# Attention units on one core: row tiles and sums in another order at a unit's edge, stacks cut at 256 columns, ScalarE tables loaded by hand

## The chip, the cores and the metric

The kernel runs on one core of a Trainium2 chip. The metric is the device time in microseconds (us) of one execution; every time below is in us unless a unit stands beside it. The time before the change is 2617.32, the median of three runs (2615.89 to 2617.87).

## The reference

One block of a network: a mixture-of-experts layer, attention, and a second mixture-of-experts layer, each added to its input (the two expert layers with a factor of 0.5). Only the attention is touched here. It works on 8 sequences of 512 rows and 512 columns with 16 heads of 32 columns, a bias that grows linearly along the keys, and a causal mask:

```python
qkv = x @ Wqkv.T + b_qkv
scores = jnp.einsum('bqhd,bkhd->bhqk', q, k) * scale
scores = scores + bias[None, :, None, :]
scores = jnp.where(causal[None, None, :, :], scores, -1000000000.0)
p = jax.nn.softmax(scores, axis=-1)
ctx = jnp.einsum('bhqk,bkhd->bqhd', p, v).reshape(B, S, D)
return ctx @ Wout.T + b_out
```

`x` is the layer norm of the rows. All is in 32-bit floats.

## The kernel before

Three stages follow one another: routing and the first expert layer, attention (`attend`), the second expert layer. In attention one sequence is a batch, and a batch is four **units**; unit u is a group of four heads (`HG`) of one sequence, and `g` (0 to 3) is its place in the batch. The loop runs seven batches, the last one stands alone. The order of work on each engine is written out by hand; engines meet through semaphores, and each engine takes its own instructions strictly in the order written.

A 32-bit product is made of three matmuls of high and low halves: q, k and v (`project`, `values`, L1100) and the output (`output`, L1100) are each twelve matmuls of 512 columns, in four chunks of three.

Work on one unit is spread over three. While unit u runs, its scores are turned into probabilities, the row maxima of unit u+1 are found, and q and k of unit u+2 are made:

- **q and k** of unit u+2: the q product stands at the edge ahead of unit u's scores, the four k chunks stand behind score tiles 0, 1, 3 and 5 (`K_AT`). ScalarE adds the bias and writes the high half (`high`, L1266), VectorE writes the low half (`low`, L1409), q first and then k. With k's low half the semaphore `s_qh` is raised.
- **Stacks** (`stacks`, SP's queue, L939 and L942): SP waits for `s_qh` and copies the halves of q and k from `qk3` into `stq` and `stk`, where a head's rows lie one above the other so that one matmul forms the whole three-part product. Columns 0 to 383 go first (`LATE = S - P`), eight transfers of 96 rows and two of the bias, and raise `s_stk`; columns 384 to 511 follow in ten more and raise `s_stl`. Each part first waits until the unit that used the place has read it (`s_b`).
- **Row tiles** (`scores_row`, L1127): sixteen matmuls of unit u+1, queries in rows, of 128, 256, 384 and 512 columns, four of each. Tile 0 waits for `s_stk`, tile 12 for `s_stl`. VectorE masks each and takes its maximum (`maximum`, L1420). `psa` holds two tiles, so tile i waits for the maximum of tile i-2. The table `A_AT` says behind which score tile they stand.
- **Maxima**: `turn_maxima` (L1133) turns the 16 columns of maxima, VectorE splits them (`negated`) and frees the bank; ScalarE's queue sends the high and the low rows into `stq` (`maxima`, L1307), which raises `s_mr`.
- **Score tiles** (L1188, L1190): sixteen pairs of matmuls of unit u, keys in rows, with bias and maxima already inside, numbered `n`; they wait for `s_mr`. ScalarE takes each exponential (`probability`, L1291).
- **Context** (L1155) in four parts (`kt`) behind score tiles 6, 10, 14 and at the end; GpSimd adds the probabilities over keys (L1025), and `sums` (L1165) adds over the partitions. ScalarE inverts the sums with a logarithm and an exponential (`inverse_sums`, L1298 and L1300), VectorE multiplies (`normalise`, L1445), GpSimd splits (L1009, L1011). ScalarE's table of functions is loaded before each of the two (ACT_TABLE_LOAD), since the compiler puts one wherever the function changes.

Where g is 1, the next sequence's rows are turned (`turn_x`), and `rows_high` and `row_low` split them. Behind the fourth unit stand the values of the next sequence (four times twelve matmuls), the sums, and the output (the same).

A **unit's edge** is the stretch on TensorE from the last score tile of one unit to score tile 0 of the next: the last context, the first q chunk, the sums of the unit before, three q chunks.

`psw` has two banks that all products, sums, transposes and maxima take in turn; the list in `uses` gives their order, and `take` waits until the bank's last content is read.

Of the kernel before, what the change touches and what calls it, by code (L numbers as in the profile page):

```python
# [21 lines left out]
P = 128  # L22
# [16 lines left out]
DC = D // P  # L39
# [61 lines left out]
def route(nc, tb, const_d, idx_d, wk_d, x_d, x1_d, xn_d):  # L101

    with ExitStack() as c:
# [47 lines left out]
        with nc.Block() as block:  # L151
# [140 lines left out]
            def _(a):  # L292
                a.wait_ge(s_half, 1)
# [84 lines left out]
def moe(nc, tb, name, w_d, xn_d, x_d):  # L378

    with ExitStack() as c:  # L380
# [50 lines left out]
        with nc.Block() as block:  # L431
# [182 lines left out]
            def _(a):  # L614
                new = [a.alloc_register(f"{name}_new_a{r}") for r in range(NS)]
# [161 lines left out]
def attend(nc, tb, d):  # L777
# [7 lines left out]
    STK = 16 * (2 * HG + 2)  # L785
# [10 lines left out]
    ROW_AT, LOW_AT = {5: 0, 6: 1, 8: 2, 9: 3}, {12: 0, 13: 1, 14: 2, 15: 3}  # L796
    RY = TB

    def uses(last):

        found = []
        for g in range(NG):
            if g:
                found += [("s", g - 1)]
            if not (last and g >= 2):
                found += [("q", g), ("k", g)]
            if g == 1 and not last:
                found += [("x", t) for t in range(TB)]
            if not (last and g == 3):
                found += [("m", g)]  # L810
        if not last:
# [46 lines left out]
    with ExitStack() as c:  # L858
# [60 lines left out]
        with nc.Block() as block:  # L919
            @block.sync  # L920
            def _(sp):
# [7 lines left out]
                def stacks(u, g4):  # L929

                    slot = (g4 % 2) * HG
                    sp.wait_ge(s_qh, u + 1)
                    for done, cols, told in ((12, slice(0, LATE), s_stk), (16, slice(LATE, S), s_stl)):
                        if not below(u, 2):
                            sp.wait_ge(s_b, u * 16 - (32 - done))
                        for j in range(HG):
                            rows = slice(j * HD, (j + 1) * HD)
                            for n, to in enumerate((stq, stk)):
                                sp.dma_start(raw(to[0:3 * HD, slot + j, cols]), raw(qk3[rows, n, :, cols])  # L939
                                             ).then_inc(told, 16)  # L940
                        for r in range(2):
                            sp.dma_start(raw(stk[3 * HD + r:3 * HD + r + 1, slot:slot + HG, cols]),  # L942
                                         raw(bias_r[g4 * HG:(g4 + 1) * HG, r, cols])).then_inc(told, 16)
# [11 lines left out]
                def batch(b):  # L955
                    last = whole(b)
                    for g in range(NG):
                        if g == 0 and not last:
                            load_x(b + 1)
                        if not (last and g >= 2):  # L960
                            stacks(b * NG + (g + 2), (g + 2) % NG)
                        if g == 1:
                            residual(b)
# [18 lines left out]
                sp.wait_ge(s_c, 8)  # L982
                stacks(0, 0)
# [14 lines left out]
            def _(g):  # L998
# [80 lines left out]
                g.wait_ge(s_rows, 64)  # L1079
# [7 lines left out]
            def _(pe):  # L1087
# [29 lines left out]
                def scores_row(u, slot, *tiles):  # L1117

                    for i in tiles:
# [3 lines left out]
                        if t == TB - 1 and i % HG == 0:  # L1123
                            pe.wait_ge(s_stl, u * STK + STK)
# [44 lines left out]
                def attention(bk, b, g, p_on, a_on, x_on):  # L1169

                    u = b * NG + g
                    if p_on:
                        out = take(bk, "q", g)
                        if g == 2:
                            pe.wait_ge(s_wfd, bk.read("x", TB - 1)[1])
                        project(out, (g + 2) % NG, 0, (0,))
                    if g:
                        sums(bk, u - 1, g - 1)
                    if p_on:
                        project(out, (g + 2) % NG, 0, range(1, DC)).then_inc(s_w, 1)  # L1180
# [3 lines left out]
                    for kt in range(TB):  # L1184
                        for j in range(HG):
# [6 lines left out]
                            if a_on and n in A_AT:  # L1192
                                scores_row(u + 1, (g + 1) % 2, *A_AT[n])
# [11 lines left out]
                            if a_on and n == (15 if x_on else 14):  # L1205
                                turn_maxima(bk, u + 1, g, (g + 1) % 2)
                    context(u, g, TB - 1)

                def batch(b):
# [3 lines left out]
                    if not last:  # L1213
                        values(bk, (0,))
                    sums(bk, b * NG + NG - 1, NG - 1)
# [14 lines left out]
                pe.wait_ge(s_rows, 64)  # L1230
# [27 lines left out]
            def _(a):  # L1258
# [43 lines left out]
                def maxima(u, slot):  # L1302

                    a.wait_ge(s_mh, u * 2 + 2)
                    for r, m in enumerate((mh, ml)):
# [23 lines left out]

                bk = Bank(None)  # L1330
# [32 lines left out]
                maxima(0, 0)  # L1363
# [7 lines left out]
            def _(v):  # L1371
# [100 lines left out]
                def batch(b):  # L1472
                    last, bk = whole(b) and b == B - 1, Bank(b)
                    for g in range(NG):
                        u = b * NG + g
                        for i in range(HG * TB):
                            if not (last and g == 3):
                                maximum(u + 1, (g + 1) % 2, i)
                            if i == 5 and g:
                                normalise(u - 1, g - 1)  # L1480
                            if i in (9, 12) and not (last and g >= 2):
# [9 lines left out]
                        if not (last and g == 3):  # L1491
                            negated(bk, u + 1, g)
                        if g == NG - 1:
# [46 lines left out]
def macaron(nc, x, idx, wk, w, wqkv, bqk, bvo, wout, const, bias, out):  # L1540
    with ExitStack() as c:
# [8 lines left out]
        d = {"wqkv": wqkv, "bqk": bqk, "bvo": bvo, "wout": wout, "bias": bias, "x1": x1, "x2": out, "xn": xn}  # L1550
# [64 lines left out]
```

## Time and profile before

| | |
|---|---|
| median of three runs | 2617.32 |
| the profiled execution | 2619.76, its span 2618.0 |
| attention, seven batches | 768.11 of the span |
| attention, the last batch up to its output | 82.89 |
| TensorE busy over the span | 2390.5 (91%) |
| ScalarE, VectorE, GpSimd busy | 1513.7, 1320.6, 1323.3 |
| ScalarE's table loads in attention | 71, of 1283 ns each |

All of the profile is of one execution, and times in it count from the span's start. A timeline row gives start, duration, engine, line, operation, output and inputs and, in brackets, how long the engine sat idle before it and what ended that. Durations of matmuls overlap, since they are pipelined: what one costs in a row of equals is the distance between starts. The granted clock is a share of TensorE's full speed: 1.00 is 2.4 GHz, 0.50 is 1.2 GHz.

### The profile page before, as it was taken

The page shows a single profiled execution, that of the slowest core. Times are in us where ns is not written, and L with a number is a line of the kernel's source. Part 1 is how long each engine was busy: PE and PEld are TensorE (multiplying, and loading weights), DVE is VectorE, ACT ScalarE, POOL GpSimd, SP SyncE. Part 2 cuts the span into 40 slices and gives each one's busy share as a digit, 9 for nine tenths or more (in the row PEclk, how much of TensorE's full clock was granted, in tenths as well). Part 3 has the DMA queues.
Part 4 walks back from the last instruction along what each step waited for, and adds up shares of the span by engine and source line. Part 5 has one row for each costly group of instructions (what it writes and reads, how often), then busy time and mean ns, then how long its engine had stood idle before and what let it go on. Part 6 is the DMA issues. An engine that isn't in the chain of part 4 may idle for free. (4 is left out here: it accounts for less than half of the span.)

```text
span 2618.0 us, 66109 instructions
## 1 busy us (share of the span) xinstructions
PE 2390.5 (91%) x12293; PEld 1811.4 (69%) x12294; DVE 1320.6 (50%) x3649; ACT 1513.7 (58%) x3761; POOL 1323.3 (51%) x1292
## 2 busy tenths in 40 slices
PE   0699999999999689998999989994999999999998
PEld 0588888888888455565655656552788888888886
DVE  8655555555533444545445454452555555555432
ACT  5666666666655335445454454542666666666654
POOL 3256555555555215344453444544465555556554
PEclk9899999999999789999999999986999999999999
DMA  8677777777720234333333333331687777878500
GB/s 303 206 191 172 187 177 176 182 182 194 178 32 0 75 97 103 97 102 90 97 101 91 104 94 97 90 98 67 158 193 192 171 172 181 191 176 195 115 0 0
DMA packets 180757, 348.81 MB, mean 133 GB/s; under 512 B 46695, under 2 KB 97767, under 8 KB 179538
## 3 DMA queue, kind: packets, MB, share of 16 engines
q0 software_dynamic: 75968, 148.61, 26.8%
q1 hardware_dynamic: 93456, 189.91, 24.8%
q10 hardware_dynamic: 11266, 9.61, 1.3%
q14 instruction: 51, 0.42, 0.1%
q8 instruction: 16, 0.26, 0.0%
HBM read 227.68 MB, written 117.44 MB: 132 GB/s over the span
## 5 line engine op out<-in xcount | busy, mean ns | idle before, releaser
L564 PE MATMUL f_psg<-f_wh,f_xh 128*128 x1272 | 531.2, 418 | 5.4 <-DVE f_idle L725 5.3
L564 PE MATMUL f_psg<-f_wh,f_xl 128*128 x1272 | 501.0, 394 | 0.0
L564 PE MATMUL f_psg<-f_wl,f_xh 128*128 x1272 | 498.2, 392 | 0.0
L507 POOL DMA_INDIRECT f_xg<-xn_rows,f_it x318 | 353.3, 1111 | 176.0 <-issue 71.1
L515 POOL DMA_INDIRECT x_rows<-f_ob,f_it x159 | 252.9, 1591 | 259.8 <-ACT f_ob L661 122.3
L515 POOL DMA_INDIRECT out<-f_ob,f_it x159 | 253.9, 1597 | 256.7 <-ACT f_ob L661 120.3
L1420 DVE CUSTOM_DVE_ANT_0 a_psa<-a_psa,cst 128x384 f32<-128x384 f32 (+3 forms) x512 | 247.6, 504 | 248.5 <-PE a_psa L1127 238.6
L661 ACT ACTIVATE f_ob<-f_pso,f_wcol 128x512 f32<-128x512 f32 x318 | 219.4, 690 | 190.8 <-PE f_pso L578 190.5
L1291 ACT ACTIVATE a_pt<-a_psb 128x256 f32<-128x256 f32 (+3 forms) x512 | 213.7, 438 | 198.5 <-PE a_psb L1190 193.3
L1025 POOL TENSOR_TENSOR a_pt<-a_pt 128x256 f32<-128x256 f32 (+2 forms) x384 | 267.0, 732 | 100.4 <-PE a_psc L1155 95.1
L732 DVE TENSOR_TENSOR f_xl<-f_psx,f_xh 128x512 fp32r<-128x512 f32 x318 | 220.0, 692 | 130.8 <-ACT f_xh L642 130.8
L743 DVE TENSOR_TENSOR f_hl<-f_psh,f_hh 128x256 fp32r<-128x256 f32 x318 | 135.1, 425 | 297.6 <-ACT f_hh L668 296.9
L564 PEld LDWEIGHTS f_psg<-f_wh,f_xl 128*128 128x128 f32 x1272 | 239.7, 188 | 57.0
L564 PEld LDWEIGHTS f_psg<-f_wh,f_xh 128*128 128x128 f32 x1272 | 240.6, 189 | 48.7 <-issue 6.9
L564 PEld LDWEIGHTS f_psg<-f_wl,f_xh 128*128 128x128 f32 x1272 | 242.1, 190 | 44.2
L719 DVE TENSOR_TENSOR f_wl<-f_wraw,f_wh 128x768 f32 x256 | 245.4, 960 | 41.9 <-issue 25.1
L578 PE MATMUL f_pso<-f_wh,f_hh 128*128 x636 | 251.2, 395 | 3.2 <-issue 3.2
L578 PE MATMUL f_pso<-f_wl,f_hh 128*128 x636 | 253.0, 398 | 0.0
L578 PE MATMUL f_pso<-f_wh,f_hl 128*128 x636 | 251.3, 395 | 0.0
L629 ACT ACTIVATE f_wh<-f_wraw 128x768 f32 x256 | 215.3, 842 | 50.1 <-DMA f_wraw<-w_in 48.2
L649 ACT ACTIVATE f_sg<-f_psg 128x256 f32<-128x256 f32 x318 | 122.2, 384 | 200.1 <-PE f_psg L564 200.1
L549 PE MATMUL f_psx<-cst,f_xg 128*128 128x128 f32 x1272 | 192.5, 274 | 33.1 <-DMA f_xg<-xn_rows,f_it 33.1
(198 smaller groups left out, 4335.4 us busy)
## 6 DMA issues: line engine op xcount, KB each, us to landing
f_wraw<-w_in SPq DMA_DIRECT2D x128, 768.0 KB, 5.8
a_stq<-a_qk SPq DMA_DIRECT2D x128, 144.0 KB
a_stk<-a_qk SPq DMA_DIRECT2D x128, 144.0 KB
r_xt<-x_in SPq DMA_DIRECT2D x8, 1024.0 KB, 14.3
xn_rows<-r_xt SPq DMA_DIRECT2D x8, 1024.0 KB, 16.6
a_xt<-x_rows SPq DMA_DIRECT2D x8, 1024.0 KB, 5.3
a_x<-x_rows SPq DMA_DIRECT2D x8, 1024.0 KB, 5.6
out<-a_x POOLq DMA_DIRECT2D x8, 1024.0 KB, 4.9
```

The lines of the kernel that those rows point to most:

```text
L507: g.indirect_dma_start(xg[:, n % XB, :], None, xn_d, bass.IndirectOffsetOnAxis(it[:, n:n + 1], 0), bounds_check=tok_max, oob_is_err=False) ...
L515: g.indirect_dma_start(x_d, bass.IndirectOffsetOnAxis(it[:, n:n + 1], 0), ob[:, n % OB, :], None, bounds_check=tok_max, oob_is_err=False, ...
L549: mm = pe.transpose(psx[:, j, k * P:(k + 1) * P], xg[:, r, k * P:(k + 1) * P], ident)
L564: mm = pe.matmul(psg[:, j, :], x[:, j, k, :], w[:, cols], start=(k == 0 and n == 0), stop=(k == DC - 1 and n == 2))
L578: mm = pe.matmul(pso[:, j, :], h[:, j, k, :], w[:, cols], start=(k == 0 and n == 0), stop=(k == IC - 1 and n == 2))
L629: a.activation(wh[:, ds(at + q * QW, QW)], wraw[r][:, q * QW:(q + 1) * QW], ACT.Copy).then_inc(s_wh[q], 1)
L661: a.activation(ob[:, r, :], pso[:, j, :], ACT.Copy, scale=wcol[:, r:r + 1]).then_inc(s_ob, 1)
L719: ins = v.tensor_tensor(wl[:, cols], wraw[r][:, q * QW:(q + 1) * QW], wh[:, cols].bitcast(F32), ALU.subtract)
L732: v.tensor_tensor(xl[:, j, :, :], psx[:, j, :].rearrange("p (k n) -> p k n", k=DC), xh[:, j, :, :].bitcast(F32), ALU.subtract).then_inc(s_ ...
L1025: g.tensor_tensor(pt[0][:, j, kt * P:S], pt[0][:, j, kt * P:S], pt[kt][:, j, :], ALU.add).then_inc(s_z, 1)
L1291: a.activation(pt[kt][:, j, :], psb[:, n % 2, 0:S - kt * P], ACT.Exp).then_inc(s_e, 1)
L1420: v.tensor_tensor_reduce(psa[:, i % 2, 0:(t + 1) * P], psa[:, i % 2, 0:(t + 1) * P], causal[:, S - (t + 1) * P:S], 1.0, 3 * NEG, ALU.add, ...
```

## The change

- **Row tiles at the edge.** The q product is written chunk by chunk (`k`), and `EDGE` places row tiles of unit u+1 behind its chunks: six for g from 1 to 3 (tiles 0 and 1 behind the first chunk), two for g = 0 (behind the last). `A_AT` holds the rest, one table for g = 0 and one for the others. The maxima are turned behind score tile 13 in all units; where g is 1 they now come ahead of the last `turn_x`, in `uses` and in VectorE's order too.
- **The last context** leaves the end of its unit and stands behind the second q chunk of the next, right ahead of the sums; in the fourth unit, behind the first tile of values.
- **Stacks.** `LATE` is 256: both parts are 256 columns wide. The bias of both halves goes in one transfer a part, from a copy in HBM (`bhl`) that the prologue writes. Row tile 8 waits for the second part, where it was tile 12.
- **Maxima rows.** ScalarE's queue sends only the high row; the low row goes out on SP's queue between the two parts of the stacks (`maxima_low`).
- **VectorE and ScalarE.** `high` of k comes behind exponential 7 and not 8, `low` of q behind maximum 10 and not 9, `normalise` behind maximum 7 and not 5.
- **Tables.** Each stage loads one table by hand at its start: one with the logarithm and the exponential for attention.

```diff
-    STK = 16 * (2 * HG + 2)
+    STK = 16 * (2 * HG + 1)
...
-    LATE = S - P
-    A_AT = {0: (0, 1), 1: (2, 3), 2: (4, 5), 3: (6,), 4: (7,), 5: (8,), 6: (9,), 7: (10,), 8: (11,), 9: (12,),
-            10: (13,), 11: (14,), 12: (15,)}
+    LATE = S // 2
+    EDGE = {0: {3: (0, 1)}, 1: {0: (0, 1), 1: (2, 3), 2: (4,), 3: (5,)}}
...
+                def maxima_low(u, slot):
+                    sp.wait_ge(s_mh, u * 2 + 2)
+                    sp.dma_start(raw(stq[3 * HD + 3:3 * HD + 4, slot * HG:(slot + 1) * HG, :].rearrange(
+                        "a h (t q) -> a (h t) q", q=P)), raw(ml)).then_inc(s_mr, 16)
...
-                    for done, cols, told in ((12, slice(0, LATE), s_stk), (16, slice(LATE, S), s_stl)):
+                    for done, cols, told in ((8, slice(0, LATE), s_stk), (16, slice(LATE, S), s_stl)):
...
-                        for r in range(2):
-                            sp.dma_start(raw(stk[3 * HD + r:3 * HD + r + 1, slot:slot + HG, cols]),
-                                         raw(bias_r[g4 * HG:(g4 + 1) * HG, r, cols])).then_inc(told, 16)
+                        sp.dma_start(raw(stk[3 * HD:3 * HD + 2, slot:slot + HG, cols]),
+                                     d["bhl"][g4 * HG:(g4 + 1) * HG, :, cols].rearrange("h r n -> r h n")
+                                     ).then_inc(told, 16)
+                        if maxima_too and done == 8:
+                            maxima_low(u - 1, (g4 + 1) % 2)
...
+                sp.dma_start(d["bhl"], raw(bias_r)).then_inc(s_rows, 16)
+                sp.wait_ge(s_rows, 80)
                 stacks(0, 0)
...
-                        if t == TB - 1 and i % HG == 0:
+                        if t == TB // 2 and i % HG == 0:
                             pe.wait_ge(s_stl, u * STK + STK)
...
-                        project(out, (g + 2) % NG, 0, (0,))
-                    if g:
-                        sums(bk, u - 1, g - 1)
-                    if p_on:
-                        project(out, (g + 2) % NG, 0, range(1, DC)).then_inc(s_w, 1)
+                    for k in range(DC):
+                        if p_on:
+                            mm = project(out, (g + 2) % NG, 0, (k,))
+                        if p_on and k == DC - 1:
+                            mm.then_inc(s_w, 1)
+                        if a_on and k in EDGE[g > 0]:
+                            scores_row(u + 1, (g + 1) % 2, *EDGE[g > 0][k])
+                        if g and k == 1:
+                            context(u - 1, g - 1, TB - 1)
+                            sums(bk, u - 1, g - 1)
...
-                            if a_on and n == (15 if x_on else 14):
+                            if a_on and n == 13:
                                 turn_maxima(bk, u + 1, g, (g + 1) % 2)
-                    context(u, g, TB - 1)
...
-                            if n in (5, 8) and not (last and g >= 2):
+                            if n in (5, 7) and not (last and g >= 2):
                                 high(bk, u + 2, g, (g + 2) % NG, n // 7)
...
+                a.preload_act_table_set("natural_log_exp_and_others")
```

TensorE before, at the edge into a unit with g = 1, from the last context to row tile 0 (`a_psc` is the context or, with `cst`, L1165, the sums; `a_psw<-a_xth` the q chunks; `a_psa` the row tiles; `a_psb` the score tiles):

```order
L1155 MATMUL a_psc<-a_pt,a_vt 32x128 [waits a_e]
...
L1100 MATMUL a_psw<-a_xth,a_wqkv_h 128x512 [waits a_wfd]
L1100 MATMUL a_psw<-a_xtl,a_wqkv_h 128x512
L1100 MATMUL a_psw<-a_xth,a_wqkv_l 128x512
...
L1165 MATMUL a_psw<-a_pt,cst 32x512 [waits a_z]
...
L1188 MATMUL a_psb<-a_stq,a_stk 128x512 [waits a_e,a_mr]
L1190 MATMUL a_psb<-a_masks 128x128
L1122 ISA
L1126 ISA [waits a_stk]
L1127 MATMUL a_psa<-a_stk,a_stq 128x128 [waits a_am] x2
```

Afterwards, the same edge up to the sums:

```order
L1117 MATMUL a_psw<-a_xth,a_wqkv_h 128x512 [waits a_wfd]
L1117 MATMUL a_psw<-a_xtl,a_wqkv_h 128x512
L1117 MATMUL a_psw<-a_xth,a_wqkv_l 128x512
L1139 ISA
L1143 ISA [waits a_stk]
L1144 MATMUL a_psa<-a_stk,a_stq 128x128 [waits a_am] x2
...
L1144 MATMUL a_psa<-a_stk,a_stq 128x128 [waits a_am]
...
L1172 MATMUL a_psc<-a_pt,a_vt 32x128 [waits a_e]
...
L1182 MATMUL a_psw<-a_pt,cst 32x512 [waits a_z]
```

The wait for `a_stk` and the first row tiles moved from behind score tile 0 to behind the first q chunk, and the last context from ahead of that chunk to behind the second.

SP's queue before, at the seam between the two parts of a unit's stacks:

```order
L939 DMA a_stk<-a_qk 96x1x384
L939 DMA a_stq<-a_qk 96x1x384
L939 DMA a_stk<-a_qk 96x1x384
L942 DMA a_stk<-a_biases 1x4x384 x2
L935 REGISTER_ALU
L939 DMA a_stq<-a_qk 96x1x128 [waits a_b]
```

Afterwards, the same seam:

```order
L950 DMA a_stq<-a_qk 96x1x256
L950 DMA a_stk<-a_qk 96x1x256
L952 DMA a_stk<-bias_rows 2x4x256
L936 ISA
L937 DMA a_stq<-a_small 1x16x128 [waits a_mh]
L946 REGISTER_ALU
L950 DMA a_stq<-a_qk 96x1x256 [waits a_b]
```

One bias transfer stands where two stood, and the low row of the maxima, with its wait, has come in between the parts.

## Rows read from the trace of the kernel before

**Rows 1.** Busy time by stretch, the seven batches: us, each engine (instructions), PEclk, DMA, GB/s.
```profile
946.00:1714.11 768.11, 711.65 (x3961) 451.39 (x3961) 399.62 (x1310) 382.54 (x679) 357.08 (x476) 0.96 0.35 95
```

**Rows 2.** Busy time by stretch, the four units of the fifth batch, cut at score tile 0.
```profile
1386.43:1410.20 23.77, 21.07 (x114) 11.63 (x113) 14.25 (x51) 13.38 (x23) 13.85 (x21) 0.86 0.50 150
1410.20:1434.33 24.13, 21.70 (x130) 12.97 (x129) 15.40 (x47) 13.97 (x27) 10.51 (x14) 0.93 0.28 65
1434.33:1454.22 19.89, 18.24 (x115) 10.69 (x113) 10.63 (x39) 12.16 (x23) 10.19 (x14) 1.00 0.45 123
1454.22:1495.60 41.38, 40.35 (x211) 28.75 (x209) 17.01 (x52) 15.17 (x27) 17.08 (x20) 1.00 0.27 74
```

**Rows 3.** TensorE's waits in the seven batches: us in total, times, longest.
```profile
PE a_psa L1127 <- DVE a_mx L1420: 31.4, 62, 1.9
...
PE a_psw L1100 <- DVE a_free L1441: 6.7, 7, 1.0
```

**Rows 4.** TensorE alone by stretch, behind the first unit's last waits: busy, PEclk.
```profile
1402.00:1408.00 6.00, 5.63 (x31) 0.50 0.68 159
```

**Rows 5.** Timeline of TensorE, edge into the second unit: start, us, row, tile sizes.
```profile
1404.22 0.80 PE L1100 MATMUL a_psw<-a_xth,a_wqkv_h 128*128 128x512 f32 x1
...
1405.80 1.94 PE L1165 MATMUL a_psw<-a_pt,cst 128*32 128x512 f32 x8
```

**Rows 6.** Timeline of TensorE, third unit and the edge behind it.
```profile
1442.35 0.44 PE L1188 MATMUL a_psb<-a_stq,a_stk 100*128 100x384 f32 x1
...
1449.10 0.43 PE L1155 MATMUL a_psc<-a_pt,a_vt 128*32 128x128 f32 x8 [0.37 <-ACT a_pt L1291]
1449.46 0.50 PE L1100 MATMUL a_psw<-a_xth,a_wqkv_h 128*128 128x512 f32 x1
...
1451.04 1.06 PE L1165 MATMUL a_psw<-a_pt,cst 128*32 128x512 f32 x8 [0.61 <-POOL a_pt L1025]
...
1452.84 0.39 PE L1100 MATMUL a_psw<-a_xth,a_wqkv_h 128*128 128x512 f32 x1
...
1454.49 0.42 PE L1127 MATMUL a_psa<-a_stk,a_stq 98*128 98x128 f32 x2
```

**Rows 7.** Timeline of ScalarE, third unit and the edge behind it.
```profile
1442.90 0.94 ACT L1291 ACTIVATE a_pt<-a_psb 128x384 f32<-128x384 f32 x2 [0.85 <-PE a_psb L1190]
1443.74 1.11 ACT L1266 ACTIVATE a_qk<-a_psw,a_bqk 128x1024 fp32r<-128x1024 f32 x1
...
1452.79 1.28 ACT L1300 ACT_TABLE_LOAD   x1
1454.08 0.63 ACT L1300 ACTIVATE a_ct<-a_ct 128x512 f32<-128x512 f32 x1
1454.72 0.60 ACT L1291 ACTIVATE a_pt<-a_psb 128x512 f32<-128x512 f32 x1
```

**Rows 8.** Timeline of VectorE, third unit, the low half of k.
```profile
1445.27 0.75 DVE L1409 SCALAR_TENSOR_TENSOR a_qk<-a_psw,a_bqk,a_qk 128x512 fp32r<-128x512 f32 x1
```

**Rows 9.** Timeline of SP's queue, stacks issued in the first and the third unit.
```profile
1398.91 0.65 SPq L939 DMA_DIRECT2D a_stq<-a_qk  x1
...
1446.18 0.65 SPq L939 DMA_DIRECT2D a_stq<-a_qk  x1
...
1451.41 1.49 SPq L942 DMA_DIRECT2D a_stk<-a_biases  x2
1453.02 0.63 SPq L939 DMA_DIRECT2D a_stq<-a_qk  x1
```

**Rows 10.** Timeline of SP's queue, last batch, the bias rows of a first part.
```profile
1751.29 1.43 SPq L942 DMA_DIRECT2D a_stk<-a_biases  x2
```

**Rows 11.** Timeline of TensorE, last batch, row tile 0 behind those bias rows.
```profile
1754.07 0.69 PE L1127 MATMUL a_psa<-a_stk,a_stq 98*128 98x128 f32 x2 [0.42 <-DMA a_stk<-a_biases]
```

**Rows 12.** DMA issues by line: KB each, median us from issue to landing.
```profile
a_x<-wout_in SPq DMA_DIRECT2D x4, 256.0 KB, 3.4
```

**Rows 13.** Timeline of TensorE, last batch, the first output product.
```profile
1797.12 0.79 PE L1100 MATMUL a_psw<-a_wout_h,a_cth 128*128 128x512 f32 x1 [5.59 <-POOL a_ctl L1011]
```

More of the change, by code:

```diff
@@ L292, in _ @@
             def _(a):
+                a.preload_act_table_set("silu_and_others")
                 a.wait_ge(s_half, 1)
@@ L614, in _ @@
             def _(a):
+                a.preload_act_table_set("silu_and_others")
                 new = [a.alloc_register(f"{name}_new_a{r}") for r in range(NS)]
@@ L807, in uses @@
             if g == 1 and not last:
-                found += [("x", t) for t in range(TB)]
+                found += [("x", t) for t in range(TB - 1)]
             if not (last and g == 3):
                 found += [("m", g)]
+            if g == 1 and not last:
+                found += [("x", TB - 1)]
         if not last:
@@ L960, in batch @@
                         if not (last and g >= 2):
-                            stacks(b * NG + (g + 2), (g + 2) % NG)
+                            stacks(b * NG + (g + 2), (g + 2) % NG, True)
+                        elif g < 3:
+                            maxima_low(b * NG + g + 1, (g + 1) % 2)
                         if g == 1:
@@ L1191, in attention @@
                                       start=False, stop=True).then_inc(s_b, 1)
-                            if a_on and n in A_AT:
-                                scores_row(u + 1, (g + 1) % 2, *A_AT[n])
+                            if a_on and n in A_AT[g > 0]:
+                                scores_row(u + 1, (g + 1) % 2, *A_AT[g > 0][n])
                             if kt and j == 2:
@@ L1214, in batch @@
                         values(bk, (0,))
+                    context(b * NG + NG - 1, NG - 1, TB - 1)
                     sums(bk, b * NG + NG - 1, NG - 1)
@@ L1229, in _ @@
                 values(bk, range(TB))
-                pe.wait_ge(s_rows, 64)
+                pe.wait_ge(s_rows, 80)
                 for i in range(HG * TB):
@@ L1300, in inverse_sums, with maxima @@
                     a.activation(ct[:, :], ct[:, :], ACT.Exp, scale=-1.0).then_inc(s_rs, 1)
-                def maxima(u, slot):
-                    a.wait_ge(s_mh, u * 2 + 2)
-                    for r, m in enumerate((mh, ml)):
+                def maxima(u, slot, rows=(0,)):
+                    a.wait_ge(s_mh, u * 2 + (2 if 1 in rows else 1))
+                    for r, m in tuple(enumerate((mh, ml)))[:len(rows)]:
                         at = 3 * HD + 2 + r
@@ L1362, in _ @@
                 high(bk, 1, 1, 1, 1)
-                maxima(0, 0)
+                maxima(0, 0, (0, 1))
                 a.wait_ge(s_bo, 1)
@@ L1478, in batch @@
                                 maximum(u + 1, (g + 1) % 2, i)
-                            if i == 5 and g:
+                            if i == 7 and g:
                                 normalise(u - 1, g - 1)
-                            if i in (9, 12) and not (last and g >= 2):
+                            if i in (10, 12) and not (last and g >= 2):
                                 low(bk, u + 2, g, (g + 2) % NG, i // 12)
@@ L1492, in batch @@
                             negated(bk, u + 1, g)
+                        if g == 1 and not last:
+                            row_low(bk, b + 1, TB - 1)
                         if g == NG - 1:
@@ L1549, in macaron @@
         x1 = hbm("x1_rows", (T, D))
-        d = {"wqkv": wqkv, "bqk": bqk, "bvo": bvo, "wout": wout, "bias": bias, "x1": x1, "x2": out, "xn": xn}
+        d = {"bhl": hbm("bias_rows", (H, 2, S)), "wqkv": wqkv, "bqk": bqk, "bvo": bvo, "wout": wout, "bias": bias, "x1": x1, "x2": out, "xn": xn}
         route(nc, tb, const, idx, wk, x, x1, xn)
```

9 lines of the change are left out of this document (6 added, 3 removed).

## The prediction

> **What bounds the kernel now.** Times are microseconds; "score tile n" is the n-th of a unit's sixteen pairs at L1188/L1190, counted from 0, and "row tile" is a matmul of L1127. The change touches the attention stage only, so I read that stage first: seven batches of the loop, 768.11 of a span of 2618.0 [rows 1], and a last one. I cut one batch at the first score tile of each unit [rows 2]: 23.77, 24.13, 19.89 and 41.38, 109.17 in all. The reader should see three things there. TensorE is busy for 21.07 of 23.77 in the first unit, so there is little left but its own work; the granted clock is 0.86 and 0.93 of full in the first two units and 1.00 in the other two; and the third unit, with nearly the same work, is 4 shorter. So the loss sits at two unit edges, and it has two parts. The first is waits: TensorE waits 31.4 for VectorE's maxima, 62 times, up to 1.9 at once, and 6.7 for the bank that the maxima's read frees, once a batch [rows 3]. The second is what follows them: behind the first unit's last waits the clock is at 0.50 from 1402 to 1408 [rows 4], and at that level the eight sums matmuls at 1405.80 take 1.94 [rows 5] where they take 1.06 in the undisturbed edge at 1451.04 [rows 6].
>
> **Part one, the row tiles at the edge.** Six row tiles of unit u+1 move in front of score tile 0 (two where g is 0). VectorE sits idle there, so its maxima get a head start and the 31.4 and the 6.7 mostly go. But row tile 0 also carries the wait for the stacks, and that now stands behind the first three q matmuls. I follow that chain in the undisturbed third unit, which starts at 1434.33.
> - Score tile 7 starts at 1442.35, 8.02 into the unit [rows 6]. Afterwards ten row tiles before it become six, all but a wait shorter: I take 0.7 off (0.4 to 1.0), so 7.3.
> - Its exponential starts 0.55 later (1442.90) and takes about 0.45; then ScalarE splits k, 1.11 [rows 7] (afterwards straight behind tile 7, not 8). VectorE's low part takes 0.75 [rows 8], with 0.1 of hand-over, and SP starts 0.2 after it. Sum 0.55+0.45+1.11+0.85+0.2 = 3.15.
> - SP issues eight stack transfers from 1446.18 to 1451.41, 5.23 [rows 9]. They carry a third less afterwards, but issuing one of 384 columns takes 0.65 and one of 128 columns takes 0.63 (1453.02), so the number of issues sets this and not their size.
> - The bias rows come ninth. How long they need shows once: the pair issued at 1751.29, 1.43 long [rows 10], held row tile 0 until 1754.07 [rows 11], 2.0 after the second one's start. The new transfer comes from HBM, which this trace shows only for large ones: 3.4 for 256 KB [rows 12]. I take 2.0, as the 8 KB are far nearer the pair's 6 KB; 3.4 is the upper end.
>
> So row tile 0 can't start before 7.3+3.15+5.23+2.0 = 17.7 into the unit. TensorE gets there earlier: q stood at 15.13 (1449.46) [rows 6]; without the last context (0.43 and its wait of 0.37), four row tiles and a wait or two it is about 13.3, and with three matmuls of q about 14. **About 3.7 of new idle time per unit**, where there were 0.37 and 0.61.
>
> The Trainium skill ("DMA: Bandwidth & Descriptors", section "Latency and other measured facts") gives HBM's access latency as 0.2 on average and 2 at high load. By that page the landing would be an estimated 2.2 to 4.0, and the sum's edges up to 2.0 later each. No run here shows it yet.
>
> Behind tile 0 the rest of the edge must still run before score tile 0: three q chunks of 0.69 (two from 1452.84 to the next start, 1454.22), the sums 1.06, the moved context 0.43, six row tiles at about 0.15 (a pair is 0.42 with its overlap) [rows 6]: 4.45 at full clock. The units become:
> - third (now 19.89): 17.7+4.45 = 22.15, **+2.26**;
> - second (now 24.13): the same chain, 22.15, **-1.98**. Here TensorE comes late itself, since x's last low part now comes behind the maxima's split and the q product needs it: some 1.4 idle there and 0.8 for the stacks;
> - first (now 23.77): SP started 12.48 in (1398.91) [rows 9], since VectorE was behind; with the head start about 11.2, so 11.2+5.23+2.0+4.45 = 22.9, **-0.9**;
> - fourth (now 41.38): its next edge has values and output, so no stack is late; fewer tiles and waits, and the last context is behind 12 value matmuls: **-1.3**.
>
> Sum -1.9 a batch, -13 over seven, **if the clock holds**. I don't think it does. In the first unit the waits brought the clock to 0.50 for at least 6 [rows 4]; the new gap of 2.5 to 3.7 has no work in it at all. At the low level the edge's 4.45 become up to 8.1 (sums 1.94 for 1.06, a factor of 1.83); the first unit's edge shows 5.98 from q to the next start (1404.22 [rows 5] to 1410.20) where the third's has 4.76, of which 0.61 is a wait, so +1.8. I take 2.1 an edge, three edges, 6.3 a batch. That makes +4.4 a batch, +31 over seven.
>
> **Part two, the smaller edits.** The last context beside the sums takes away a 0.37 wait (counted above). The low maxima rows now go out on SP behind nine stack issues, at about 16.5 of the unit, and delay the second half of the stacks by one issue; score tile 0 needs them at 22, so that is covered. Row tile 8 now needs that second half: issued by about 22.9 and landed by 25, wanted at about 25; nothing to spare, price 0 to 1 a unit, taken as 0. The bias write in the prologue stands where SP waits for the first q and k anyway: 0, and 3.4 once if that wait were gone. The tables: 71 loads of 1.28 leave ScalarE. In the loop they hide: the exponential of the sums ends at 1454.71 and score tile 0's begins at 1454.72, when its scores have just arrived [rows 7]. Their cover ends only in the last batch, where TensorE waits 5.59 for sums, logarithm, table, exponential and split in turn [rows 13]: **-1.3, once**.
>
> The Trainium skill ("ScalarE: Activation LUTs", section "What ACT_TABLE_LOAD costs") puts a drain of 1.38 on top of the load. The trace differs: the load at 1452.79 ends at 1454.07 and the exponential starts at 1454.08 [rows 7], so the row decides.
>
> The last batch: its first two edges lose 2 to 3 and 1 to 2 by the same chain, its other two win 2 with the table: +3 in all.
>
> **Sum.** 31+3 = +34. The profiled execution took 2619.76 (1.8 around its span), so 2654; it stands 2.4 above the median 2617.32, so the forecast for the median is **2651**.
>
> **Rivals.**
> - *The clock holds.* Everything as above without the 6.3: -13+2 = 2606. Its place is the three edges; each edge that keeps 2.4 GHz gives 2.1 a batch back, so with one dropping edge of three the change is even (2617), and with none it is faster. For it: the edge at 1450 had 0.37 and 0.61 of idle and kept 1.00 [rows 2, 6]. Against it: the new gaps are three times as long and in one piece.
> - *The stacks come in time.* If SP started 3.7 earlier, TensorE's own order would set the pace: 14+4.45 = 18.5 for the third unit, some 21 and 20 for the first two, -9.8 a batch, 2550. From a landing 3.7 earlier on it decides. Against it: 5.23 of issue and 3.15 of chain stand in the rows and aren't changed.
> - *The tables were on the path.* 71 x 1.28 = 91 off, 2526. For it: exponential and score tile 0 meet at 1454.72. Against it: they only meet, and afterwards the edge is longer.
> - *Also the second halves are late*, with 1 a unit and the bias at 3.4: +50 more, 2700.
>
> **How the numbers follow.** Chances: forecast 0.60 (2625 to 2685, its ends from 1.0 to 3.6 an edge for the clock and 2.0 to 2.5 for the bias), clock holds 0.13, one edge drops 0.10, stacks in time 0.10, tables 0.03, late halves 0.04. From 2600 to 2690 lie forecast, clock cases and little else: 0.80. A measurement tells some 0.2% (5) from no change: faster 0.13+0.10+0.03 = 0.26, same 0.10, slower 0.64.
>
> **What would show it.** In the new profile: TensorE's wait list led by row tiles waiting for a stack transfer, about 3 each at the edge into the third and fourth unit; units of about 24, 24, 24 and 40; a clock of 0.50 just behind the edges' gaps; almost no waits for maxima; one table load a stage. I am wrong if row tile 0 starts without a wait, or if the gap is there and the clock stays at 1.00.

## The result, and the profile after

The median went from 2616.61 (four runs) to 2640.77 (four runs): a ratio of 1.0095 with a 95% interval of 1.0077 to 1.0114, 24 us slower. Forecast were 2651 and a range of 2600 to 2690. In the profiled executions the span grew by 18.9, from 2618.0 to 2636.9: 15.1 in the seven batches, 3.2 in the last one up to its output, and the rest outside these. Lines moved a little: row tiles are L1144 now, score tiles L1210 and L1212, the sums L1182, the stacks L950 and L952.

Busy time by stretch in the kernel after, the four units of one batch (the columns are those of [rows 1]):

```profile
1502.98:1528.69 25.71, 22.28 (x119) 13.30 (x119) 16.29 (x60) 9.70 (x20) 13.82 (x21) 0.87 0.49 144
1528.69:1550.98 22.29, 19.84 (x131) 12.58 (x130) 15.65 (x48) 11.45 (x24) 10.26 (x14) 1.00 0.28 64
1550.98:1575.32 24.34, 20.78 (x115) 12.36 (x114) 10.98 (x40) 9.69 (x20) 10.17 (x14) 0.86 0.44 116
1575.32:1615.80 40.48, 39.43 (x208) 28.25 (x206) 15.71 (x43) 12.09 (x24) 17.01 (x20) 1.00 0.25 66
```

Against [rows 2], the second and the fourth unit became shorter, the first and above all the third longer. Cut in the same way, the means over the seven batches are:

| unit | before | after | change | forecast |
|---|---|---|---|---|
| first | 24.03 | 25.04 | +1.0 | +1.2 |
| second | 23.99 | 22.34 | -1.65 | +0.1 |
| third | 19.90 | 23.62 | +3.7 | +4.4 |
| fourth | 41.39 | 40.47 | -0.9 | -1.3 |
| batch | 109.3 | 111.5 | +2.15 | +4.4 |

The third unit took 24.3 to 24.5 in five batches and 21.7 to 21.8 in two; the first 25.1 to 25.7 in five and 24.0 in two.

TensorE's waits in the seven batches after and the first 12 us of the last one (total, times, longest), where [rows 3] were led by the maxima:

```profile
PE a_psa L1144 <- DMA a_stk<-bias_rows: 22.5, 12, 2.6
PE a_psw L1150 <- DVE a_mx L1443: 16.0, 28, 0.8
PE a_psb L1210 <- ACT a_pt L1313: 11.8, 22, 0.5
PE a_psa L1144 <- DVE a_mx L1443: 10.9, 28, 1.1
PE a_psw L1117 <- DVE a_xtl L1426: 9.6, 7, 1.4
```

A new wait leads: row tile 0 for the stacks, seven times about 2.5 at the edge into the fourth unit, five times 0.4 to 1.7 at the edge into the second. The third unit shows how it arises. First its timeline on SP's queue:

```profile
1561.12 0.60 SPq L950 DMA_DIRECT2D a_stq<-a_qk  x1
...
1566.29 0.44 SPq L952 DMA_DIRECT2D a_stk<-bias_rows  x1
```

and on TensorE, at the edge behind it:

```profile
1558.14 0.45 PE L1210 MATMUL a_psb<-a_stq,a_stk 100*128 100x384 f32 x1
...
1564.85 0.48 PE L1117 MATMUL a_psw<-a_xth,a_wqkv_h 128*128 128x512 f32 x1
...
1568.30 0.68 PE L1144 MATMUL a_psa<-a_stk,a_stq 98*128 98x128 f32 x2 [2.51 <-DMA a_stk<-bias_rows]
...
1571.05 1.93 PE L1182 MATMUL a_psw<-a_pt,cst 128*32 128x512 f32 x8
```

and TensorE alone over short stretches there (busy time, granted clock, DMA share and GB/s):

```profile
1566.00:1567.00 1.00, 0.00 (x0) 1.00 0.63 145
1567.00:1568.00 1.00, 0.00 (x0) 0.78 0.39 91
1568.00:1574.00 6.00, 5.70 (x26) 0.50 0.58 134
```

Score tile 7 starts 7.16 into the unit, SP starts 10.14 in, eight transfers take it 5.17, the bias goes out ninth and row tile 0 starts 2.01 after that, 17.32 in. TensorE stood still for 2.51, its clock fell to 0.50 in that gap, and the eight sums took 1.93 where [rows 6] have 1.06.

### The profile page after: what moved, and what is told of

The parts are those of the page before. It is cut to its first block and busy times, and to the rows that moved or that the text cites. A ratio compares the mean times of both kernels' runs of the same rounds, so it can differ in the third digit from the quotient of the medians.

```text
span 2636.9 us, 65996 instructions
## 1 busy us (share of the span) xinstructions
PE 2390.7 (91%) x12293; PEld 1823.7 (69%) x12294; DVE 1329.8 (50%) x3649; ACT 1422.6 (54%) x3691; POOL 1319.7 (50%) x1292
## 5 line engine op out<-in xcount | busy, mean ns | idle before, releaser
L721 DVE TENSOR_TENSOR f_wl<-f_wraw,f_wh 128x768 f32 x256 | 245.4, 960 | 42.2 <-issue 25.3
L1144 PE MATMUL a_psa<-a_stk,a_stq 98*128 98x384 f32 (+3 forms) x512 | 189.1, 391 | 42.6 <-DMA a_stk<-bias_rows 28.5
```

The lines of the kernel that those rows point to most:

```text
L721: ins = v.tensor_tensor(wl[:, cols], wraw[r][:, q * QW:(q + 1) * QW], wh[:, cols].bitcast(F32), ALU.subtract)
L1144: pe.matmul(psa[:, i % 2, 0:(t + 1) * P], stq[0:3 * HD + 2, h, t * P:(t + 1) * P], stk[0:3 * HD + 2, h, 0:(t + 1) * P], start=True, stop=T ...
```

## The experiments

The theory: the stop for the stacks, and the clock that falls with it, make the loss. The rivals: the other edits cost it, or the row tiles' new place is bad even with the stacks in time. In the x_ kernels with added lines the line numbers stand a few higher.

**Does the place of the row tiles make the loss?** Two kernels put row tiles 0 and 1 back behind the last q chunk, and with them tiles 2 to 5 back among the score tiles: at the edges into the second and fourth unit, or at all three. The first:

```diff
-    EDGE = {0: {3: (0, 1)}, 1: {0: (0, 1), 1: (2, 3), 2: (4,), 3: (5,)}}
...
-                        if a_on and k in EDGE[g > 0]:
-                            scores_row(u + 1, (g + 1) % 2, *EDGE[g > 0][k])
+                        if a_on and k in EDGE[g == 2]:
+                            scores_row(u + 1, (g + 1) % 2, *EDGE[g == 2][k])
...
-                            if a_on and n in A_AT[g > 0]:
+                            if a_on and n in A_AT[g == 2]:
```

> The changed kernel, with row tiles 0 and 1 back behind the four q chunks at the edges into the second and the fourth unit (attention g 1 and 3), the order of the table for g 0; the edge into the third unit keeps the new order. Theory (the wait for the stacks, and the clock that falls behind it, made the loss): the seven stack waits of 2.5 us into the fourth unit go (17.6), the five that cost a lower clock give 2.6 each (13), the stack waits of 0.4 to 1.7 into the second unit go (5.2) with some of the lower clock there; TensorE then waits more for the maxima, since VectorE has lost its head start (some 4 us over the attention). Third units near 19.9 us, first units 23.5 to 24, sum about -35: near 2606, under the kernel before. Rival (something else that the change brought, as the split at 256, the bias from HBM or the context tile beside the sums, made the third and first units longer): third units stay at 21.7 to 24.4, time 2635 or more.

> The changed kernel with row tiles 0 and 1 behind the four q chunks at all three edges. Theory: as the run with two late edges, but the second unit loses what the new order gave it, back from 22.3 towards the 24.1 of the kernel before: 7 x 1.8 = 12.6 us slower than that run, near 2618. Rival (the second unit's gain came from the other edits: context beside the sums, low rows of the maxima on SP, the table of x): its second units stay near 22.3 and the time is that of the run with two late edges, within 3 us.

Measured: 1.0009 [1.0000, 1.0019] with two late edges, 1.0024 [1.0013, 1.0035] with three. All other edits are still in, so the place alone makes most of the loss (nine tenths of it by the two ratios). The gain that the theory forecast (2606) did not come. Two units of the first kernel:

```profile
1431.09:1449.62 18.53, 17.49 (x111) 10.14 (x110) 9.38 (x30) 9.69 (x20) 10.18 (x14) 1.00 0.43 116
1449.62:1492.11 42.49, 40.63 (x212) 29.12 (x211) 17.19 (x52) 12.18 (x24) 17.03 (x20) 1.00 0.31 78
```

The third unit came down to 18.5, below the forecast of 19.9, but the fourth rose by 2.0, and the second by 2.4 in the mean (24.7 for 22.3): row tiles taken from an edge are done inside the next unit. The second units of the kernel with three late edges took 23.9 in the mean, 23.1 in four batches and 24.4 to 25.9 in three. So the new order at the edge into the third unit does not keep the second unit at 22.3 when the edge before it is late, which neither theory of that run had. Its time is near the theory's 2618, but the step from the first kernel is 4 us by the two ratios and not 12.6.

A place between the two:

```diff
+            2: {2: (0, 1), 3: (2, 3)}}
```

> The changed kernel, at the edges into the second and the fourth unit with row tiles 0 and 1 behind q chunk 2 and row tiles 2 and 3 behind q chunk 3 (between the new place and that of the two late edges, where the first two stood behind the last chunk and the fourth unit took 2.0 us more). Theory (a place 3.3 us later than the new one is enough to outlast the stacks, and two row tiles more ahead of the unit keep part of VectorE's head start): no stack wait, clock 1.0, third unit 19 to 19.5, fourth 41 to 41.5, first 23.5, second 23: 2600 to 2608. Rival (what one unit gains the other loses, since VectorE's maxima set both): sum of third and fourth unit 61.0 as with the two late edges, near 2618.

Measured: 1.0010 [1.0000, 1.0020]. The rival holds: third and fourth unit are 18.95 and 42.1, in sum what they were with two late edges.

**Is it the stop that lowers the clock?** Twelve products whose results nobody reads, ahead of the wait:

```diff
                     for k in range(DC):
                         if p_on:
                             mm = project(out, (g + 2) % NG, 0, (k,))
...
+                        if g == 3 and p_on and k == 0:
+                            for f in range(12):
+                                pe.matmul(psa[:, f % 2, :], wqkv[0][:, 0, 0:P], xth[:, 0, :], start=True, stop=True)
```

> The changed kernel with twelve more 512-column products (results never read, bank overwritten by row tiles 0 and 1) ahead of the wait for the stacks at the edge into the fourth unit: twelve at 0.213 us fill the gap of 2.5 us with work. Theory (the stop of TensorE is what lowers the clock, and the stop itself is set by the stacks): the stack wait there falls to 0 to 0.3 us, row tile 0 runs at the same time as before, the clock stays at 1.0 behind the edge, the five third units of 24.3 to 24.5 come to 21.7, the two of 21.7 stay: -13 us, near 2628. Rival (the clock falls because of the narrow row tiles and sums that follow, not because of the stop): the clock falls all the same, time unchanged or up to 3 us longer.

Measured: 1.0036 [1.0023, 1.0049], 15 below the changed kernel by the two ratios. TensorE's timeline and the unit's row:

```profile
1447.13 2.92 PE L1200 MATMUL a_psa<-a_xth,a_wqkv_h 128*128 128x512 f32 x12
1449.88 0.36 PE L1144 MATMUL a_psa<-a_stk,a_stq 98*128 98x128 f32 x2
...
1451.48 1.04 PE L1182 MATMUL a_psw<-a_pt,cst 128*32 128x512 f32 x8
```

```profile
1432.48:1454.19 21.71, 20.66 (x127) 13.04 (x126) 11.07 (x40) 9.70 (x20) 10.21 (x14) 1.00 0.47 121
```

More work made the kernel faster. Row tile 0 starts 17.40 into the unit, where it did before; the sums behind it are back at 1.04, and the third unit is 21.7 to 22.0 in all seven batches. The narrow row tiles and the sums still follow, now at full clock, so the rival is out. At this edge the stop itself lowers the clock, and that costs 2.6 (24.3 against 21.7), on top of the stop's own 2.5.

**What makes the stacks late?** Two edits, each at another part of the chain. A count for each head, with the bias sent first, so that row tile 0 waits for three transfers and not for nine (of the four semaphores three are ones that the start of the stage has done with):

```diff
-                        if i == 0:
-                            pe.wait_ge(s_stk, u * STK + STK)
+                        if t == 0:
+                            pe.wait_ge((s_stk, s_bq, s_in, s_cb)[i], told0(u, i) + (32 if i else 48))
```

and k's two halves one step earlier, so that SP can start earlier:

```diff
-                            if n in (5, 7) and not (last and g >= 2):
+                            if n in (5, 6) and not (last and g >= 2):
...
-                            if i in (10, 12) and not (last and g >= 2):
+                            if i in (10, 11) and not (last and g >= 2):
```

> The changed kernel with a count of its own for each head's pair of stack transfers, the bias transfer issued first: row tile 0 now waits for three transfers instead of nine, row tiles 1, 2 and 3 for two more each. Nothing is moved on TensorE. Theory (the gap at the edge is SyncE issuing eight transfers one behind the other, about 0.65 us each, and row tile 0 standing behind all of them): row tile 0's wait into the fourth unit falls from 2.5 to under 0.3 us, row tiles 1 to 3 wait 0.8 at most, the lower clock behind this edge goes, third units 20 to 20.5 (mean of the changed kernel 23.6), first units 23 to 24 (25.0): -30 to -40 us, near 2606. Rival (all of the transfers land together, so that their order does not matter): waits and time as in the changed kernel, 2641.

> The changed kernel with the high part of k one exponential earlier on ScalarE and its low part one maximum earlier on VectorE. Theory (the wait for the stacks is the end of the chain exponentials, high k, low k, SyncE): SyncE starts the stacks 1.4 us earlier in the first and third unit, the wait into the fourth unit falls from 2.5 to about 1.1, that into the second (0.4 to 1.7) to 0; 7 x 1.4 + 5 = 15 us less even if the clock falls as often, 30 less if it holds: 2611 to 2626. Rival (ScalarE's eighth exponential, now behind the high part of k, holds up TensorE by about 0.5 us in three units of each batch): it takes 10 us back, near 2631 to 2641.

Measured: 1.0028 [1.0014, 1.0041] with the count per head, 0.9959 [0.9946, 0.9971] with k early, which alone turns the loss into a gain. With the count per head row tiles 0 and 1 start without a wait (1659.12); 1.32 of it moved to row tiles 2 and 3, whose heads come later:

```profile
1659.12 0.34 PE L1147 MATMUL a_psa<-a_stk,a_stq 98*128 98x128 f32 x2
...
1660.48 0.32 PE L1147 MATMUL a_psa<-a_stk,a_stq 98*128 98x128 f32 x1 [0.27 <-DMA a_stk<-a_qk]
1661.85 0.32 PE L1147 MATMUL a_psa<-a_stk,a_stq 98*128 98x128 f32 x1 [1.05 <-DMA a_stk<-a_qk]
```

Third units are 20.55 to 20.58, close to what was expected. The time, 2621, missed the forecast of 2606. In the trace the clock fell at the other edges: four of the seven second units took 23.6 to 23.7, and four first units 24.3 to 25.2. That is a part of the miss only, since the profiled execution took 2613.5, the shortest of the eight.

With k early, SP starts 8.75 into the third unit (1535.04, the unit starts at 1526.29), 1.39 earlier, and 10.68 into the first (1492.93 from 1482.25), 1.64 earlier:

```profile
1492.93 0.61 SPq L950 DMA_DIRECT2D a_stq<-a_qk  x1
...
1535.04 0.60 SPq L950 DMA_DIRECT2D a_stq<-a_qk  x1
```

Row tile 0 into the fourth unit starts 1.2 earlier (16.12 into the third unit for 17.32), but TensorE's own way to it became 0.45 shorter too, since its wait for exponentials, 11.8 in the changed kernel, left the list. So the rival's price had the wrong sign, and the wait only fell to 1.7 in six batches and 1.0 in one. First and third units each gained 2.1 in the mean; four of the first took 22.1 to 22.2, all at a clock of 1.00. The time, 2602.55, is below the forecast of 2611 to 2626.

**Both together, and the gap at the edge into the third unit.**

> The changed kernel with both edits that each took part of the stack wait: a count per head (bias first), and k's high and low part one step earlier. Theory (the two gains are of the same wait, 2.5 us into the fourth unit: three of nine transfers to wait for, and a start 1.4 us earlier): no stack wait over 0.5 us in the seven batches, clock 1.0 behind the edges into the second and the fourth unit; units 22.1, 22.0, 20.0, 40.0 = 104.1 against 106.7 a batch in the run with k early: 18 us less over seven batches and 2 in the last, 2582; up to 2590 if the clock falls at the edge into the third unit (the wait of 1.37 for x's last low part), which it did in four batches of the run with the count per head. Rival (the stop only moves on: with the stacks in time TensorE waits as long for the maxima): 2598 to 2603, no better than k early alone.

Measured: 2577.50, 0.9852 [0.9835, 0.9868], 1.5% under the kernel before and below the 2582 of the theory. The first and the third unit of a batch, and two stops at the edge into the third unit:

```profile
1368.41:1389.58 21.17, 19.45 (x120) 11.83 (x119) 16.17 (x60) 9.82 (x20) 13.81 (x21) 1.00 0.51 157
...
1411.52:1430.65 19.13, 17.92 (x116) 10.86 (x114) 11.20 (x40) 9.71 (x20) 10.19 (x14) 1.00 0.45 122
```

```profile
1093.56 0.77 PE L1120 MATMUL a_psw<-a_xth,a_wqkv_h 128*128 128x512 f32 x1 [1.37 <-DVE a_xtl L1430]
...
1406.47 0.47 PE L1120 MATMUL a_psw<-a_xth,a_wqkv_h 128*128 128x512 f32 x1 [1.37 <-DVE a_xtl L1430]
```

With the stacks in time the early place pays: the two units are 2.6 and 0.8 shorter than in [rows 2]. What is left is the wait of 1.37 for x's last low part. In it the clock fell in the second batch (the first matmul behind it takes 0.77, the unit 24.65) and held in the fifth (0.47, 21.94), in waits of the same length, at the same place in the unit (both end 16.89 in). It fell so in three of the seven batches. Two ways to fill that gap came next: row tiles 0 and 1 and the last context moved ahead of q's first chunk, or six products nobody reads. Here the first of them:

```diff
+                    early = a_on and g == 2
+                    if early:
+                        scores_row(u + 1, (g + 1) % 2, *EDGE[1][0])
+                        context(u - 1, g - 1, TB - 1)
```

> The same, and at the edge into the third unit row tiles 0 and 1 and the last context tile ahead of q's first chunk, so that they lie in the wait of 1.37 us for x's last low part. Theory: 0.34 + 0.43 = 0.77 us of that wait filled with work that is due anyway, 0.6 left: 5 us less than the run without it, and the clock holds there, up to 8 more: 2572 to 2580. Rival (q's first chunk then ends as late as before and the context tile or the row tiles find their own wait, for the last exponential or the stacks): no change within 3 us.

> The run with both edits, and six more 512-column products (results never read) in the wait of 1.37 us for x's last low part: six at 0.213 us fill 1.28. Theory (it is the stop that lowers the clock at this edge): second units 22.0 in every batch; against the run with both edits without these products the time falls by 1.5 us for each batch in which the clock fell there, 0 to 10 us. Rival (the products push q's first chunk back or the clock is not touched): 0 to 3 us slower.

Measured: 0.9891 [0.9874, 0.9907] and 0.9886 [0.9870, 0.9903], both slower than without. Neither tested its theory, since the added work stood behind q's wait for a bank, and that is a wait for the same low part. In the first of them the row tiles wait for it, and the clock fell in that wait or just behind it in all seven batches (second units 23.7 to 25.3):

```profile
PE a_psa L1147 <- DVE a_xtl L1435: 10.3, 7, 1.5
```

The second just ran its six products after the gap, and six of its second units are 23.2 to 23.5, at a clock of 1.00, where the run without them has 21.94 at that clock. With the same lines ahead of `take`:

```diff
+                    early = a_on and g == 2
+                    if early:
+                        scores_row(u + 1, (g + 1) % 2, *EDGE[1][0])
+                        context(u - 1, g - 1, TB - 1)
                     if p_on:
                         out = take(bk, "q", g)
```

> The run with both edits, and at the edge into the third unit row tiles 0 and 1 and the last context tile ahead of q's first chunk, this time ahead of the wait for q's bank of results too (in the run before this one they stood behind that wait, which is for x's last low part as well, and only the order behind the gap changed: 2588). Theory: row tiles 0 and 1 (0.34 us) run at once, the context tile after the last exponential, and 0.77 us of the wait of 1.37 is filled with work that is due anyway: second unit 21.9 less 0.6 to 0.8 at full clock, 5 us in seven batches, near 2573. The clock at this edge fell in three batches of the run with both edits and in all seven of the last one, over gaps of the same length; if it falls in all seven here too, +7 us, 2580. Rival (the row tiles or the context tile find a wait of their own for the stacks or the last exponential): within 3 us of 2577.5.

Measured: 2570.79, 0.9839 [0.9820, 0.9859], the lowest of all, though its interval overlaps that of the run without the move (0.9852 [0.9835, 0.9868]). What is gained shows in the trace: two waits of 0.49 and 0.22 are left of the 1.37, the clock holds at this edge, and the second unit takes 21.35 to 21.6 in all seven batches:

```profile
1394.88 0.43 PE L1175 MATMUL a_psc<-a_pt,a_vt 128*32 128x128 f32 x8 [0.49 <-ACT a_pt L1322]
1395.54 0.47 PE L1120 MATMUL a_psw<-a_xth,a_wqkv_h 128*128 128x512 f32 x1 [0.22 <-DVE a_xtl L1435]
```

```profile
1378.64:1400.02 21.38, 19.67 (x131) 12.54 (x130) 15.64 (x48) 11.76 (x24) 10.24 (x14) 1.00 0.37 86
```

**The edits priced at nothing.** The kernel before with the tables alone, and with the new stacks alone (split at 256, bias in one transfer from HBM):

> The kernel before with the three hand-written table loads alone. Theory: ScalarE loses some 70 automatic loads of 1.28 us (91 us of its busy time), but it waits for TensorE and VectorE at most of the places where they stand, so the kernel's time falls by 0 to 4 us: 2613 to 2617. Rival (the loads stand in the chain from the sums to the exponentials): up to 91 us, 2526; a third of them on the path would be 2587.

> The kernel before with the new stacks alone: split at 256 columns, one transfer of both bias rows from HBM instead of two from SBUF; order on TensorE and all else as before. Theory (the split and the source of the bias cost nothing by themselves): 2612 to 2618, no new stack wait. Rival (the second half, now wanted from row tile 8 on, or the transfer from HBM comes late): stack waits of 1 to 2 us in three units of each batch, 2635 to 2655.

Measured: 0.9999 [0.9989, 1.0009] and 0.9999 [0.9987, 1.0012]. With the tables alone ScalarE is busy 90 less (1424.1 against 1513.7), and none of it shows in the time. The split costs nothing while row tile 0 stands late.

## Why the prediction was right, and where it was wrong

**Row tile 0's chain: right within 0.2 in each term.** Score tile 7 at 7.3, measured 7.16; 3.15 to SP's start, measured 2.98; issues 5.23, measured 5.17; landing 2.0, measured 2.01; the edge behind tile 0 4.45, measured 4.3 at full clock (17.40 to 21.71 with the added products). The gap was smaller, 2.5 and not 3.7: row tile 0 came 0.4 sooner than the sum, and TensorE reached the wait 14.8 into the unit, 0.8 later than the estimate. And the stops stand at other edges than forecast, into the fourth unit and, shorter, into the second. Into the third none came: the 1.4 for x's last low part is there (1.37), the 0.8 for the stacks is not.

The Trainium skill ("DMA: Bandwidth & Descriptors", section "Latency and other measured facts") had led to an estimated landing of 2.2 to 4.0. The trace lies under that with 2.01, beside 2.0 for the pair from SBUF. The same row of that page of the Trainium skill counts the access as the main part of a transfer's fixed cost of about 2, so the estimate had it twice; the 2.01 agrees with the row.

**The clock at three edges: the step that failed.** The sum took 2.1 at each edge, 6.3 a batch. Into the fourth unit the clock fell in five batches of seven, at 2.6 each (1.9 a batch). Into the second it fell in five as well, but the first units are only 1.45 longer there (25.46 against 24.01 in the means, 1.0 a batch). Into the third it held in all seven, although TensorE waited 1.37 there; the second unit came to 22.3 against the forecast of 22.15 for full clock. So the term of 6.3 measured 2.9. The edge into the third unit alone makes 15 of the 31 us that the seven batches were to lose. The prediction's own price for one edge that keeps its clock, 2.1 a batch, would have given 2636.

**The first unit: the right size by a wrong way.** At full clock it takes 24.0 and not 22.9, and that, by luck, took back 1.1 a batch of what the clock was priced too high. SP's start was to move from 12.48 to 11.2 by VectorE's head start. It came 12.32 in (1515.30). There is no head start in this unit: its own edge has two row tiles behind the last q chunk, and high k waits for exponential 7, which TensorE paces. The run with k early shows that this order set it. And the clock had fallen to 0.50 by 1520, ahead of the stop for the stacks, behind shorter waits. So it was in all five batches in which it fell; in the two where it held, the stop for the stacks was the longest at this edge, 1.72. TensorE in the first unit of the kernel after:

```profile
1514.69 0.38 PE L1210 MATMUL a_psb<-a_stq,a_stk 100*128 100x256 f32 x1 [0.53 <-ACT a_pt L1313]
...
1517.29 0.50 PE L1144 MATMUL a_psa<-a_stk,a_stq 98*128 98x512 f32 x1 [0.69 <-DVE a_mx L1443]
...
1518.80 0.28 PE L1150 MATMUL a_psw<-cst,a_mx 128*16 128x128 f32 x1 [0.68 <-DVE a_mx L1443]
...
1522.62 0.68 PE L1144 MATMUL a_psa<-a_stk,a_stq 98*128 98x128 f32 x2 [0.84 <-DMA a_stk<-bias_rows]
```

With k early, in the same unit of the same batch, the first of these waits is gone, the second is 0.34, and the clock stays at 1.00.

**The waits for maxima: missed.** They were to go almost entirely; 26.9 of them remain, against 35.1 before. Those of the row tiles fell from 31.4 to 10.9, but those of the matmul that turns the maxima rose from 3.7 to 16.0. Only the 6.7 for the maxima's bank went.

**The small terms.** Fourth unit -0.9 for -1.3. Last batch +3.2 for +3, by luck: its first two units took 4.7 and 3.9 more, where 2 to 3 and 1 to 2 were forecast, and the rest won 5.3 and not 2, with the output's wait at 4.76 where [rows 13] have 5.59: 0.8 and not 1.3. The tables and the split alone came to nothing that the time shows. The Trainium skill ("ScalarE: Activation LUTs", section "What ACT_TABLE_LOAD costs") charges a drain beside each load. In [rows 7] there is none, and the run with the tables alone can't tell, for even the loads themselves cost nothing that the time shows.

Three sums of the prediction are off by little, and none moves the forecast: 3.15 adds up to 3.16, the -9.8 of the stacks in time to -9.6, and one dropping edge gives 2621 by the prediction's own prices, not 2617.

**Where the expected gain of the change went.** The early row tiles are worth 2.0 in the fourth unit and 2.4 in the second, and the third takes 3.2 to 5.9 back (18.5 with the tiles late, 21.7 or 24.4 with them early), of which the stop is 2.5 and its clock 2.6. With SP's start 1.4 to 1.6 earlier and three transfers to wait for instead of nine, the same order gives 102.3 a batch where the clock holds and 103.9 in the mean, against 109.3 before. That is the rival of the stacks in time, made true: it was priced at 2550, and 2577.5 came, mainly since the second unit, priced at 20, takes 21.9 at full clock and 23.0 in the mean, with the 1.37 for x's last low part in it.

Why the clock fell in one wait of 1.37 and held in another stays open. So do the shares of the last context's new place, of the low maxima row on SP's queue and of the earlier turn of the maxima, which had no runs of their own.

## What to carry to other kernels

Before moving work to an earlier place, follow the chain that feeds its first instruction back to the engine that starts it, and see whether that start can move too: here one step on ScalarE and VectorE and a finer count turned a loss of 0.9% into a gain of 1.5%. Price a new stop of TensorE twice, once for itself and once for the clock behind it, but give the second part a chance for each edge. And when a gap is to be filled, put the work ahead of every wait at that place, the wait for the result's bank included.

## What the runs showed of the hardware

- Twelve needless products made the kernel 15 us faster: TensorE's clock stayed at 2.4 GHz (1.00) behind them, and the unit fell from 24.3 to 21.7.
- In the same wait of 1.37 at the same edge the clock stayed at 1.00 in one batch and fell to 0.50 in another (units of 21.94 and 24.65).
- SP issues one transfer of 96 rows every 0.65, with 256 columns here as with 384 before, and took 0.63 for one of 128 [rows 9]; behind 8 KB from HBM row tile 0 started 2.01 after the issue, behind 6 KB from SBUF 2.0 [rows 10, 11].
- Taking 90 us of table loads off ScalarE left the time at 0.9999 [0.9989, 1.0009].
